# Decoder layer on one core: a new order of the attention loop's exps, copies, turns and weighings

**Profile.** One profiled execution on the slowest core, in us unless ns is written; L12 is line 12 of the kernel. 1 busy time (PEld: TensorE's weight loads), 2 busy tenths in 40 slices (PEclk: granted clock), 3 DMA queues, 4 the chain that ended last, 5 costly groups with the idle time before them and its releaser, 6 DMA issues.

```text
span 330.3 us, 6009 instructions
## 1 busy us (share of the span) xinstructions
PE 265.0 (80%) x1959; PEld 201.5 (61%) x1959; DVE 287.3 (87%) x492; ACT 249.7 (76%) x467; POOL 206.3 (62%) x142
## 2 busy tenths in 40 slices
PE   7999977788877776667777776799899999889990
PEld 6544456566656665555565555586465566589980
DVE  1787879999999999999999999988969988882574
ACT  2569999999998989899999999963587768422341
POOL 7510519999999999898988989957000000570244
PEclk9999979999999999999999999999999999979996
DMA  7996311232423143323231320000000000016000
GB/s 159 299 303 195 129 64 62 67 128 65 128 66 127 63 130 125 99 95 108 84 128 64 127 66 0 4 0 1 2 0 2 2 0 3 18 40 154 9 31 27
DMA packets 15362, 26.25 MB, mean 79 GB/s; under 512 B 1955, under 2 KB 8892, under 8 KB 15332
## 3 DMA queue, kind: packets, MB, share of 16 engines
q1 hardware_dynamic: 14564, 24.76, 24.3%
q0 software_dynamic: 768, 1.11, 1.1%
HBM read 23.49 MB, written 2.51 MB: 79 GB/s over the span
## 4 chain that ended last, share of the span: by engine, by line
PE 35%; DVE 24%; POOL 16%; issue 15%; ACT 6%; DMA 1%; DVEq 1%; POOLq 0%; SPq 0%; ACTq 0%
DVE arena L1338 18%; POOL arena L462 14%; PE bank L788 13%; PE bank L832 4%; DVE acc L1348 3%; PE bank L1040 3%; PE bank L1198 3%; PE bank L1206 3%; ACT arena L720 2%; PE bank L854 2%; PE bank L1059 2%; ACT arena L691 2%; PE bank L820 2%; DMA cw<-in_L_attn_convb_w 1%; PE bank L983 1%
## 5 line engine op out<-in xcount | busy, mean ns | idle before, releaser
L462 POOL TENSOR_TENSOR arena<-arena,k_maskT 128x1024 f32<-128x1024 f32 x64 | 150.7, 2400 | 34.9 <-DVE arena L1325 19.5
L1338 DVE TENSOR_TENSOR_SCAN arena<-bank,arena 128x512 f32<-128x512 f32 x128 | 147.1, 1224 | 0.8 <-issue 0.8
L788 PE MATMUL bank<-ident,arena 128*128 128x128 f32 x714 | 105.1, 282 | 50.1 <-DVE arena L1338 44.3
L788 PEld LDWEIGHTS bank<-ident,arena 128*128 128x128 f32 x714 | 76.7, 141 | 84.3 <-DVE arena L1338 57.9
L583 ACT ACTIVATE bank<-delta,a_neg 128x508 f32<-128x508 f32 x128 | 88.3, 692 | 6.6 <-DVE arena L1338 5.8
L629 ACT ACTIVATE conv_in_T<-bank,c_col 128x256 f32<-128x256 f32 x192 | 80.4, 473 | 8.4 <-PE bank L788 7.7
L940 PE MATMUL bank<-ident,conv_in_T 128*128 128x128 f32 x384 | 52.5, 273 | 0.0
L940 PEld LDWEIGHTS bank<-ident,conv_in_T 128*128 128x128 f32 x384 | 44.2, 141 | 0.6
L474 POOL TENSOR_SCALAR rstd<-moments 128x2 f32<-128x2 f32 (+3 forms) x5 | 1.2, 247 | 53.4 <-DVE moments L1394 53.4
L1348 DVE SCALAR_TENSOR_TENSOR acc<-bank,c_col,acc 128x256 f32<-128x256 f32 x64 | 28.0, 490 | 0.0
L691 ACT ACTIVATE arena<-bank 128x1024 f32<-128x1024 f32 x16 | 16.4, 1024 | 13.2 <-PE bank L788 13.2
(11 more groups left out here) (181 smaller groups left out, 323.2 us busy)
## 6 DMA issues: line engine op xcount, KB each, us to landing
k_maskT<-b_rows SPq DMA_DIRECT2D x32, 512.0 KB, 3.7
w_sb<-in_L_ffn_w SPq DMA_DIRECT2D x1, 2048.0 KB, 9.9
dispatched_tokens<-zeros SPq DMA_DIRECT2D x1, 650.0 KB, 18.0
x_tok<-in_x SPq DMA_DIRECT2D x1, 512.0 KB, 4.4
ctx_tok<-in_ctx SPq DMA_DIRECT2D x1, 512.0 KB, 4.4
out<-uT SPq DMA_DIRECT2D x1, 512.0 KB, 4.4
arena<-dispatched_tokens SPq DMA_DIRECT2D x1, 260.0 KB, 3.4
early_weights<-in_L_attn_in_proj_w SPq DMA_DIRECT2D x1, 256.0 KB, 5.2
```

Of the source, the lines that this page charges most:

```text
L462: gp.tensor_tensor(dBx[g % 2][h], du[:, dr, h, :], b_bc[:, g % RING, :], ALU.mult).then_inc(dBx_ok, 1)
L788: return pe.transpose(dst, src, ident[0:src.shape[0], 0:src.shape[0]])
L1338: ve.tensor_tensor_scan(o, a, v, 0.0, ALU.mult, ALU.add).then_inc(scanned, 1)
```

**Starting point.**

| | us |
|---|---|
| median of 3 runs | 332.53 (332.07 to 333.0) |
| profiled execution, its own time | 332.31 |
| its span in the profile | 330.3 |
| TensorE busy (PE) | 265.0 (80%) |
| VectorE busy (DVE) | 287.3 (87%) |
| ScalarE busy (ACT) | 249.7 (76%) |
| GpSimd busy (POOL) | 206.3 (62%) |

**Task.**

```python
x = _layernorm(x + mamba_both_ways(x))                      # 8 batches x 128 tokens x 128
# cross attention: 16 heads of 8, queries from x, keys and values from ctx
Q = query @ Wq.T; K = key @ Wk.T; V = value @ Wv.T
scores = einsum('bqhd,bkhd->bhqk', Qh, Kh) / sqrt(HEAD_DIM)
attn = softmax(scores, axis=-1)
out = einsum('bhqk,bkhd->bqhd', attn, Vh).reshape(b, s, 128) @ Wo.T
x = _layernorm(x + out)
# routed feed-forward: 8 experts, each token to its best one, 160 places an expert
logits = tokens @ gate_w; probs = softmax(logits); expert_idx = argmax(probs)
...
x = _layernorm(x + ffn(x))
```

**Modification.** On ScalarE the exp of half i now stands ahead of the copy of the turned exps of half i - 1. On TensorE the turn of the exps goes to the end of a step; the two halves of a batch are weighed together in odd steps, behind the turn of the values; there are three buffers for the turned exps instead of two, and the semaphore for the first half of a weighing goes. The projection of the second half of the values (v1), the turn of the residual's last part and the last queries change their steps. On VectorE the moments of a batch stand between the maximum and the subtraction of an even half, the residual is added after it, and in the last half the moments of batch 4 and the copy of raw4 stand between the maximum and the subtraction; on TensorE the turn of raw4 comes earlier and the weighing of the last odd step later than the logits.

```diff
@@ -164,7 +164,7 @@
 
         qT = uT[:, 0, 0, :]
         prob = [arena[:, c, :].rearrange("p (h k) -> p h k", h=CH) for c in range(3)]
-        probT = [arena[:, 3 + c, :].rearrange("p (h k) -> p h k", h=CH) for c in range(2)]
+        probT = [arena[:, 3 + c, :].rearrange("p (h k) -> p h k", h=CH) for c in range(3)]
         avT = [arena[:, 6, BANK * c:BANK * c + BANK] for c in range(2)]
         o_tok = [arena[:, 7, S * c:S * c + S] for c in range(2)]
         oT = [arena[:, 7, S * c:S * c + S] for c in range(2, 4)]
@@ -204,7 +204,6 @@
         turned, acc_ok, part_ok, added = sem("turned"), sem("acc_ok"), sem("y_part_ok"), sem("added")
         var_ok, rstd_ok, x1_ok, x2_ok = sem("var_ok"), sem("rstd_ok"), sem("x1_ok"), sem("x2_ok")
         exp_ok = sem("exp_ok")
-        av_half = sem("av_half")
         v_zero = sem("v_zero")
         masks_ok = sem("k_masks_ok")
         gate_d, gate_exp, route_mask = sem("gate_shifted"), sem("gate_exp"), sem("route_mask")
@@ -237,21 +236,25 @@
         plan += [(f"y{p}", Y_BANK + p) for p in range(PAIRS)]
         plan += [("centred", 2), ("yTA", 0), ("oA", 1), ("oB", 2), ("rTA", 0), ("qA", 1), ("v0", 5)]
         plan += [("s0", 0, 2), ("s1", 2, 2), ("oC", 7), ("rTB", 4), ("qB", 6)]
-        BETWEEN = {3: [("v1", 7)], 4: [("rTC", 7)], 5: [("qC", 7)]}
         for i in range(2 * B):
             if 1 <= i < 2 * B - 1:
                 plan += [(f"s{i + 1}", 2 * ((i + 1) % 2), 2)]
-            plan += BETWEEN.get(i, [])
+            if i == 4:
+                plan += [("qC", 7)]
+            if i % 2 == 0 and i >= 6:
+                plan += [(f"wo{i // 2 - 3}", 7)]
             if i % 2 == 1 and i >= 5:
                 plan += [(f"avq{i // 2 - 2}", 7)]
-            if i % 2 == 0 and i >= 6:
-                plan += [(f"oT{i // 2 - 3}", 7)]
+            if i % 2 == 1 and i >= 3:
+                plan += [(f"av{i // 2 - 1}", 6)]
+            if i % 2 == 1 and 5 <= i < 2 * B - 1:
+                plan += [(f"oT{i // 2 - 2}", 7)]
+            if i == 3:
+                plan += [("rTC", 7)]
             if i >= 1:
                 plan += [(f"pT{i - 1}", 4, 2)]
-            if i % 2 == 0 and i >= 2:
-                plan += [(f"av{i // 2 - 1}", 6)]
-            if i % 2 == 0 and i >= 6:
-                plan += [(f"wo{i // 2 - 3}", 7)]
+            if i == 6:
+                plan += [("v1", 6)]
         plan += [("raw0", 0), ("raw4", 1), ("logits0", 0), (f"oT{B - 3}", 7), (f"pT{2 * B - 1}", 4, 2), (f"av{B - 1}", 6), ("count0", 2)]
         plan += [(f"avq{B - 2}", 3), (f"avq{B - 1}", 0), (f"wo{B - 3}", 7), (f"oT{B - 2}", 1), (f"oT{B - 1}", 2)]
         plan += [(f"wo{B - 2}", 3), (f"wo{B - 1}", 4), ("raw1", 5), ("raw2", 6), ("logits1", 1), ("count1", 2)]
@@ -683,12 +686,9 @@
             def copy_probs(c):
 
                 to_read(sc, f"pT{c}")
-                if c >= 2:
-                    if c % 2:
-                        to_read(sc, f"av{c // 2 - 1}")
-                    else:
-                        sc.wait_ge(av_half, c // 2)
-                was_read(f"pT{c}", sc.activation(probT[c % 2].rearrange("p h k -> p (h k)"),
+                if c >= 3:
+                    to_read(sc, f"av{(c - 3) // 2}")
+                was_read(f"pT{c}", sc.activation(probT[c % 3].rearrange("p h k -> p (h k)"),
                                                  bank[:, 4:6, :].rearrange("p a t -> p (a t)"), ACT.Copy))
 
             def copy_values(b):
@@ -704,14 +704,8 @@
                 evacuate(f"oT{b}", oT[b % 2], lambda ap: ap[:, 0:S])
 
             for i in range(2 * B):
-                if i == 5:
-                    copy_queries("C")
                 if i == 2 * B - 1:
                     evacuate("raw0", rawT[:, half(0)])
-                if i >= 1:
-                    copy_probs(i - 1)
-                if i == 4:
-                    copy_part("rT", "C", res1T)
                 if i == 0:
                     copy_part("rT", "B", res1T)
                 if i in (0, 4, 8):
@@ -720,12 +714,19 @@
                 sc.activation(prob[i % 3], prob[i % 3], ACT.Exp, scale=rstd[:, i // 2:i // 2 + 1]).then_inc(exp_ok, 1)
                 if i == 0:
                     copy_queries("B")
+                if i == 3:
+                    copy_part("rT", "C", res1T)
+                if i % 2 == 1 and 5 <= i < 2 * B - 1:
+                    copy_out(i // 2 - 2)
+                if i == 4:
+                    copy_queries("C")
+                if i >= 1:
+                    copy_probs(i - 1)
                 if i % 2 == 1 and i >= 3:
                     copy_values(i // 2 - 1)
-                if i == 3:
+                if i == 6:
                     copy_v(1)
-                if i % 2 == 1 and i >= 5:
-                    copy_out(i // 2 - 2)
+            copy_out(B - 3)
             copy_probs(2 * B - 1)
             route_exp(0)
             copy_values(B - 1)
@@ -1057,10 +1058,8 @@
                 for h in range(CH * c, CH * c + CH):
                     g, j = h // GH, h % GH
                     last = pe.matmul(dst[32 * j:32 * j + 32, S * g:S * g + S], v_pad[:, b, h, :],
-                                     probT[c][:, h % CH, :], start=True, stop=True)
-                if not c:
-                    last.then_inc(av_half, 1)
-                else:
+                                     probT[i % 3][:, h % CH, :], start=True, stop=True)
+                if c:
                     filled(f"av{b}", last)
 
             def turn_values(b):
@@ -1126,32 +1125,33 @@
             for i in range(2 * B):
                 if 1 <= i < 2 * B - 1:
                     scores(i + 1)
-                if i == 5:
+                if i == 4:
                     queries("C")
                 if i % 2 == 0 and i >= 6:
-                    turn_out(i // 2 - 3)
+                    project_out(i // 2 - 3)
                 if i == 2 * B - 1:
                     turn_residuals("raw0", 0, HB)
-                if i >= 1:
-                    turn_probs(i - 1)
-                if i == 4:
-                    turn_res1("C")
-                if i == 2 * B - 1:
                     turn_residuals("raw4", HB, HB + 1)
                 if i % 2 == 1 and i >= 5:
                     turn_values(i // 2 - 2)
                 if i == 2 * B - 1:
+                    turn_probs(i - 1)
                     gate_logits(0)
-                if i >= 2:
+                if i % 2 == 1 and i >= 3:
+                    weigh_values(i - 3)
                     weigh_values(i - 2)
+                if i % 2 == 1 and 5 <= i < 2 * B - 1:
+                    turn_out(i // 2 - 2)
                 if i == 3:
+                    turn_res1("C")
+                if 1 <= i < 2 * B - 1:
+                    turn_probs(i - 1)
+                if i == 6:
                     values(1, range(HB))
-                if i % 2 == 0 and i >= 6:
-                    project_out(i // 2 - 3)
             turn_out(B - 3)
             turn_probs(2 * B - 1)
+            count_tokens(0)
             weigh_values(2 * B - 2)
-            count_tokens(0)
             weigh_values(2 * B - 1)
             turn_values(B - 2)
             turn_values(B - 1)
@@ -1424,6 +1424,10 @@
                 src = to_read(ve, f"wo{b}")
                 was_read(f"wo{b}", ve.tensor_tensor(res2[:, b, :], src[:, 0:D], x1[:, b, :], ALU.add))
 
+            def end_batch(b):
+                wait_read(ve, f"wo{b}")
+                moments_of(res2, b)
+
             def shift_scores(i):
 
                 c = i % 2
@@ -1436,8 +1440,11 @@
                 steps[0] += 1
                 ve.tensor_reduce(rmax[:, c, :], src, AX.X, ALU.max).then_inc(dve, 1)
                 max_done = steps[0]
-                if i % 2 == 1 and i >= 7:
-                    add_residual(i // 2 - 3)
+                if i % 2 == 0 and i >= 8:
+                    end_batch(i // 2 - 4)
+                if i == 2 * B - 1:
+                    end_batch(B - 4)
+                    evacuate("raw4", rawT[:, S * HB:S * HB + S], lambda ap: ap[:, 0:S])
                 ve.wait_ge(dve, max_done)
                 was_read(f"s{i}", ve.tensor_tensor(prob[i % 3], src, rmax[:, c, :].unsqueeze(2).to_broadcast([P, CH, S]),
                                                    ALU.subtract))
@@ -1500,27 +1507,20 @@
                 ve.tensor_tensor(slot_u[:, bs], slot, over, ALU.add).then_inc(slots_ok, 1)
                 ve.reciprocal(x2[:, bs, D], total).then_inc(slots_ok, 1)
 
-            def end_batch(b):
-                wait_read(ve, f"wo{b}")
-                moments_of(res2, b)
-
             for i in range(2 * B):
                 shift_scores(i)
                 if i == 2:
                     add_x("C")
                 if i == 3:
                     moments_1("C")
+                if i % 2 == 0 and i >= 6:
+                    add_residual(i // 2 - 3)
+                if i % 2 == 1 and i >= 5:
+                    normalize_values(i // 2 - 2)
                 if i in (4, 5):
```

(7 more changed lines are left out.)

**Estimate beforehand.** TensorE was taken to bound the kernel where the change acts. Savings of 1.6 us in early steps, 0.4 in four batches and 0.2 at the end sum to 2.2 off 332.53: 330.3 us, between 328.6 and 332.0.

**Effect.** New time over old: 0.9911, so faster.

The changed kernel takes 329.5 us (329.12 to 329.82); the kernel before took 332.36 us beside it. The ratio is 0.9911, with a 95% interval of 0.9892 to 0.9929: 2.9 us off, where 2.2 were forecast. The span falls from 330.3 to 327.2 us. The first line is TensorE's busy time on the page of the changed kernel.

The account below looks back on a forecast made before the run.

Parts of the forecast that it names:

- the first steps: Before the steady batches: TensorE's waits of 1.09 and 0.52 us for exps behind a copy both go, 1.6 us off.
- the end stretch: Last exp no longer waits for a copy, VectorE's moments and copy about cancel that: 0 to 0.4 us, say 0.2.
- the steady stretch: From 251.91 to 277.85 us: joining two weighings removes the short wait between them, 0.1 us for each of four batches, 0.4 us.
- The exp that TensorE seems to wait for hides almost no time: From 251.91 to 277.85 us: TensorE is busy 24.92 of 25.94 us, its matmul groups nearly fill a batch's 6.48 us.
- VectorE's wait of 2.55 us for the first turned values: At the first values turned: the wait shrinks, but TensorE was busy meanwhile, so nothing is counted for it.
- VectorE becomes the next limit: From 251.91 to 277.85 us: VectorE, busy 23.68 of 25.94 us, limits next, so there is not much more to win.
- The feared loss: Odd steps' value turns wait for VectorE's normalization and the last exp is delayed: some 0.4 us a batch, 334 us; 0.08 slower.

**Why the time came out where it did.**

The time fell from 332.36 to 329.5 us, 2.9 us off, where 2.2 off to 330.3 had been forecast. The total was near, but in part by luck: at TensorE's marks the first steps gave 0.4 us less than forecast, and the steady and the end stretch 1.3 us more.

- **The main cause.** Before the change the steady stretch of the attention was bound by a ring of steps on two engines, ScalarE and TensorE, and not by TensorE alone: exp, turn of its 8 blocks, copy of the turned half, and only then the next exp. The exps started every 3.24 us, 6.48 us a batch of two halves. The change opens the ring, and TensorE's own groups are what is left: 6.14 us. The runs show both sides of it: with the exp put back behind the copy in the changed kernel the batch takes 7.03 us and the kernel 335.18 us; with only the exp moved ahead and the values turned ahead of the exps, on the old kernel, the batch takes 6.27 us and the kernel 330.63 us. This pair of moves brings 1.6 of the 2.9 us.
- **The rest, 1.3 us between the pair and the whole change at the last turn of exps,** was not tried move by move. An estimate from the rows: seven joined weighings at 0.13 us (1.01 us for 32 matmuls against twice 0.57) make 0.9, and the standstill of TensorE for the copy of the last queries, 0.38 us instead of 0.78 with the pair, makes 0.4.
- **"The exp that TensorE seems to wait for hides almost no time" was the step that failed.** TensorE was busy 24.92 of 25.94 us, and that was read as a limit. But 0.72 of the 1.02 us left over was one standstill for an exp at the end of that stretch, and a wait of 0.21 us in each steady batch (6.48 against 6.27 us for the same groups) shows as only 0.10 us of idle time, as the records of matmuls overlap: in the timeline the turn at 258.40 lasts to 259.93, and the weighing behind it starts at 259.86. The evenly spaced exps were in the same trace. The Trainium skill's Perfetto Trace Analysis (Engine Utilization) says that in a well-optimized kernel at least one engine should approach full utilization, which it counts against the engine's peak rate; the 96% of this stretch is a share of busy time and no such figure, and something else set the pace there.
- **The steady stretch was mis-sized.** Forecast: 0.1 us a batch, from the joined weighings alone. Measured: 0.34 to 0.35 us, of which 0.13 are the weighings and 0.21 the opened ring (6.48 to 6.27 without joined weighings).
- **The first steps were put at 1.6 us and gave 1.17.** Forecast: both standstills of TensorE for exps go, 1.09 and 0.52 us. The second went; the first became 0.62 us, because the PSUM banks of the turned exps come free only with the copy, and that now stands behind the exp. With the pair of moves TensorE was therefore 1.11 us ahead at the scores of half 5 (239.21 instead of 240.32), and a new standstill of 0.78 us for the copy of the last queries took most of it back: 0.42 us ahead at the scores of half 9. In the whole change that standstill is 0.38 us, three weighings are joined by then, and TensorE is 1.17 us ahead there. Counting VectorE's wait of 2.55 us for the first turned values as nothing was right: the wait is gone and the maximum behind it starts 2.65 us earlier (247.54 to 244.89), while TensorE gained less than half of that, and moving 1 us of TensorE's work across this place left the time at 329.12 us.
- **"VectorE becomes the next limit" did not happen**: it is busy 17.48 of 18.41 us in three batches, but the chain of waits stays on TensorE. VectorE came into the chain with the exp moved ahead alone: there the values were turned behind the exps, VectorE's division waited for them, and a ring of turn, division, maximum, subtraction, exp and copy took 6.81 us a batch. The kernel took 332.72 us, no gain.
- **The end stretch was put at 0.2 us** (the last exp no longer waits for a copy, against moments and a copy that VectorE does before the last subtraction) **and gave 0.87** from the scores of half 15 to the last turn of exps. Most of it comes with the pair of moves alone, which gave 0.76 there with the moments in their old place. In the whole change, one standstill of TensorE ahead of a turn is 0.31 us for a copy instead of 0.72 us for an exp. From the last turn to the end nothing moved (49.3 us in both). So the gain does not need the new place of the moments; what that does by itself was not tried.
- **The feared loss, 0.4 us a batch from turning the weighed values out behind VectorE's division, did not come.** That turn starts 0.22 us after the division ends (257.57 and 257.79 us), behind the 32 weighings, with no standstill in TensorE's matmuls.

What stays open is what the earlier place of the last queries is worth by itself. With them back in their old step the kernel took 335.09 us, but a copy had also come to stand behind an exp, and TensorE's clock fell.

**What to carry to other kernels.**

Look at the starts of one repeated operation: if they are evenly spaced where the steps of the busiest engine are not equal, look for a ring across engines that sets the pace, however busy that engine looks. Opening a ring at one place can close the next one (6.81 us instead of 6.48 here), so its parts should be judged together: two changes of which one gave nothing and the other lost 2.75 us gained 1.6 us as a pair. Measure a reordered kernel at marks of equal work on the engine that bounds it; the engine that had waited shows a lead that is not time.

**What the runs showed of the hardware.**

With the last queries put back in the changed kernel, TensorE's granted clock fell in the execution that was profiled. The busy times in four stretches of that run (PE, PEld, DVE, ACT, POOL; then the granted clock):

```profile
241.00:243.70 2.70, 1.13 (x4) 0.30 (x4) 2.67 (x4) 2.55 (x3) 0.00 (x0) 1.00 0.00 0
243.70:245.70 2.00, 1.14 (x3) 0.37 (x4) 0.20 (x1) 0.79 (x2) 0.00 (x0) 0.85 0.00 0
245.70:250.00 4.30, 4.30 (x47) 3.29 (x49) 3.15 (x6) 1.35 (x3) 0.00 (x0) 0.67 0.00 0
250.00:256.00 6.00, 6.00 (x66) 4.03 (x63) 4.72 (x11) 4.94 (x7) 0.00 (x0) 1.00 0.01 3
```

TensorE was busy 1.13 of 2.70 and 1.14 of 2.00 us, and then ran at a mean of 0.67 of full speed over 4.30 us of solid work, partly at 1.2 instead of 2.4 GHz, before the clock was back at 1.00: the 32 weighings took 1.94 us, against 1.08 us in the changed kernel, whose clock stayed at 1.00 there. So on top of the two standstills of 1.60 and 0.78 us came 0.86 us in these weighings alone. The Trainium skill's TensorE: Matmul & The Clock Gate (Part 1) says that the throttled state is the default and activity releases it; this trace agrees, with 0.67 after the two half-idle stretches and 1.00 after 4.30 us of solid work. The other three executions of that kernel had spans of 332.6 to 334.0 us at a mean clock of 0.962 to 0.972, where the profiled one had 330.8 us at 0.984 (only the profiled one has a trace).
